# The first product of each running sum of softmax rows, on ScalarE instead of VectorE

**Trace summary.** How to read it: one execution, slowest core, us unless ns; L and a number is a source line. 1 busy time by engine, 2 the same in 40 slices (tenths; PEclk the granted TensorE clock), 3 DMA queues, 4 the chain that set the end, 5 groups by cost and what they waited for, 6 DMA issues and landing times. The chain is left out here.

```text
span 913.1 us, 14027 instructions
## 1 busy us (share of the span) xinstructions
PE 883.7 (97%) x4154; PEld 725.0 (79%) x4154; DVE 762.2 (83%) x1009; ACT 694.2 (76%) x1678; POOL 551.6 (60%) x471
## 2 busy tenths in 40 slices
PE   5999999999999999999999999999999998899998
PEld 5778888888888888887878887888888776678887
DVE  5899888888888988898889889888988997977344
ACT  3788888888888888888888888888888776653332
POOL 2566765666576657665757575657575758653223
PEclk9999999999999999999999999999999999999999
DMA  9010001000100010001000010001000000000001
GB/s 286 6 59 1 1 0 36 13 1 1 35 12 0 1 35 12 0 1 35 12 0 0 2 45 0 0 1 46 0 0 1 1 1 1 0 1 13 20 16 46
DMA packets 18296, 16.92 MB, mean 19 GB/s; under 512 B 3264, under 2 KB 17472, under 8 KB 18240
## 3 DMA queue, kind: packets, MB, share of 16 engines
q1 hardware_dynamic: 18240, 16.33, 5.8%
HBM read 14.23 MB, written 2.10 MB: 18 GB/s over the span
## 5 line engine op out<-in xcount | busy, mean ns | idle before, releaser
L762 PE MATMUL score<-qk 128*128 128x512 f32 x1536 | 404.2, 399 | 10.1 <-POOL qk L394 5.8
L1072 DVE TENSOR_REDUCE nmax<-score 128x1 f32<-128x1024 f32 x256 | 311.7, 1217 | 85.2 <-PE score L762 82.4
L762 PEld LDWEIGHTS score<-qk 128*128 128x128 f32 x1536 | 280.9, 189 | 74.3 <-ACT prob L628 9.9
L628 ACT ACTIVATE prob<-score,nmax 128x1024 f32<-128x1024 f32 x256 | 283.8, 1109 | 54.5 <-DVE nmax L1072 53.9
L1083 DVE SCALAR_TENSOR_TENSOR psumw<-prob,rz,psumw 128x1024 f32<-128x1024 f32 x224 | 315.7, 1409 | 0.2
L394 POOL TENSOR_TENSOR qk<-praw,qk 128x512 fp32r<-128x512 f32 x124 | 197.1, 1590 | 188.3 <-ACT qk L529 188.3
L406 POOL TENSOR_TENSOR attn<-attn,ysc 128x256 f32<-128x256 f32 x248 | 240.6, 973 | 69.0 <-ACT ysc L556 59.3
L526 ACT ACTIVATE praw<-proj 128x512 f32<-128x512 f32 x126 | 75.6, 600 | 63.6 <-PE proj L731 61.8
L556 ACT ACTIVATE ysc<-ybank,colsum 128x256 f32<-128x256 f32 x242 | 100.5, 469 | 10.2 <-POOL attn L406 7.7
L731 PE MATMUL proj<-hTh,wqkh 128*128 128x512 f32 x252 | 99.4, 394 | 0.2 <-ACT praw L526 0.2
L731 PE MATMUL proj<-hTh,wqkl 128*128 128x512 f32 x252 | 98.8, 392 | 0.0
(11 more groups left out here) (146 smaller groups left out, 1088.6 us busy)
## 6 DMA issues: line engine op xcount, KB each, us to landing
wraw<-in_L_attn_w_qkv SPq DMA_DIRECT2D x24, 256.0 KB, 2.8
x<-in_L_attn_x SPq DMA_DIRECT2D x4, 512.0 KB, 7.2
woraw<-in_L_attn_w_o SPq DMA_DIRECT2D x8, 256.0 KB, 2.6
out<-attn SPq DMA_DIRECT2D x16, 128.0 KB, 1.7
prob<-in_L_wmod SPq DMA_DIRECT2D x2, 512.0 KB, 6.4
wdraw<-in_L_ffn_wq_down SPq DMA_DIRECT2D x1, 704.0 KB, 4.4
attn<-in_L_ffn_wq_gate SPq DMA_DIRECT2D x1, 640.0 KB, 8.4
attn<-in_L_ffn_wq_up SPq DMA_DIRECT2D x1, 640.0 KB, 5.7
```

The costliest lines, as they stand in the source:

```text
L628: nc.scalar.activation(prob[:, t % 4, :], score[t % 2][:, :, :], ACT.Exp, bias=nmax[:, t % 4:t % 4 + 1], scale=1.0, accum_out=zsum[:, t % ...
L762: last = nc.tensor.matmul(score[buf][:, h, :], st[:, tile], mov[:, h * BANK:(h + 1) * BANK], start=n == 0, stop=n == 2)
L1072: nc.vector.tensor_reduce(nmax[:, t % 4:t % 4 + 1], score[t % 2][:, :, :], AX.XY, ALU.max, negate=True).then_inc(max_done, 1)
```

**Starting point.**

| what | value |
|---|---|
| median of 3 runs | 915.34 us |
| span of the profiled execution | 913.1 us |
| TensorE matmul, busy | 883.7 us (97%) |
| VectorE, busy | 762.2 us (83%) |
| ScalarE, busy | 694.2 us (76%) |
| GpSimd, busy | 551.6 us (60%) |
| ScalarE, busy from 420 to 520 us | 84.88 us |
| VectorE, busy from 420 to 520 us | 88.30 us |
| granted TensorE clock from 420 to 520 us | 1.00 |
| TensorE's weight loads waiting for ScalarE's exponential, 120 to 790 us | 8.0 us, 16 times |

**Task.**

```python
scores = jnp.einsum('bhqd,bhkd->bhqk', q, k) / jnp.sqrt(jnp.float32(D_HEAD))
probs = jax.nn.softmax(scores, axis=-1)
values = jnp.einsum('bhqk,bhkd->bhkd', probs, v)      # = v * probs.sum over q
values = values.transpose(0, 2, 1, 3).reshape(b, s, N_HEADS * D_HEAD)
out = jnp.einsum('bsf,fh->bsh', values, w_o)
```

**Patch.** VectorE no longer writes the first product of a unit. ScalarE writes it, as a copy with a scale per row, right after its exponential of the unit's step 2, and raises the same semaphore. The other seven steps of the sum stay on VectorE, each still waiting for the one before it.

```diff
+            def start_sums(p, t):
+
+                act.wait_ge(rz_done, p * STEPS + t + 1)
+                nc.scalar.activation(psumw[:, t // QT % 2, :], prob[:, t % 4, :], ACT.Copy,
+                                     scale=rz[:, t % 4:t % 4 + 1]).then_inc(acc_done, 1)
+
...
                     nc.scalar.activation(prob[:, t % 4, :], score[t % 2][:, :, :], ACT.Exp,
                                          bias=nmax[:, t % 4:t % 4 + 1], scale=1.0,
                                          accum_out=zsum[:, t % 4:t % 4 + 1]).then_inc(exp_done, 1)
+                    if t % QT == 2:
+                        start_sums(p, t - 2)
...
             def run_acc(p, t):
 
                 s, par, buf = t % STEPS, (t % STEPS) // QT % 2, t % 4
+                if s % QT == 0:
+                    return
                 dve.wait_ge(rz_done, p * STEPS + t + 1)
-                if s % QT == 0:
-                    last = nc.vector.tensor_scalar_mul(psumw[:, par, :], prob[:, buf, :], rz[:, buf:buf + 1])
-                else:
-                    dve.wait_ge(acc_done, p * STEPS + t)
-                    last = nc.vector.scalar_tensor_tensor(psumw[:, par, :], prob[:, buf, :],
-                                                          rz[:, buf:buf + 1], psumw[:, par, :],
-                                                          ALU.mult, ALU.add)
-                last.then_inc(acc_done, 1)
+                dve.wait_ge(acc_done, p * STEPS + t)
+                nc.vector.scalar_tensor_tensor(psumw[:, par, :], prob[:, buf, :], rz[:, buf:buf + 1],
+                                               psumw[:, par, :], ALU.mult, ALU.add).then_inc(acc_done, 1)
```

**Effect.** Change in run time: +2.2%.

The kernel with the change takes 934.57 us (median of 4 runs, 934.18 to 935.56), beside 915.14 us for the kernel before in the same comparison (914.18 to 915.52). The ratio is 1.0222, 95% interval 1.021 to 1.0234: 19.4 us slower. The profiled execution's span is 932.4 us, 19.3 us longer than before.

A forecast was written before the change was run, and what follows sets the result against it. TensorE was taken to set the pace, stalled only when ScalarE keeps a score tile: half of 32 units paying 0.9 us make 14 us, half of it kept, some 7 us, giving 922.5 us (range 914 to 932 us).

The forecast's parts named there:

- TensorE sets the pace: Where the change acts, TensorE loads weights without a gap; other engines cost time only when they keep a score tile from it.
- VectorE's time was free: Taking 32 VectorE products of about 0.75 us (24 us) away gains nothing, since the next maximum waited 1.24 us for scores.
- ScalarE's product takes 1.15 us: Each of the 32 added ScalarE activations over 128x1024 takes an estimated 1.15 us, 37 us more on ScalarE.
- the exponential of step 3 ends 0.2 us ahead of the scores of step 5: In the first unit read, slack is 0.2 us, so the extra 1.15 us stalls TensorE by about 0.9 us.
- Half of the units pay: Half of 32 units lose 0.9 us; in the next unit ScalarE idles 0.95 us after step 3's exponential, absorbing nearly all.
- the 14 us of the forecast's sum: Total TensorE stall at step 5's scores, from half of 32 units paying 0.9 us each, before any is given back.
- Half of the loss is given back: A stall lets later, existing waits for ScalarE shrink, so only half of the 14 us is kept, some 7 us.
- The other side, about 914 us: ScalarE idle time absorbs the addition in nearly every unit; not slower. Chances: faster by over 0.2% 0.13, within 0.2% 0.19.

**Why the prediction had the way right and the size wrong.**

The forecast was 922.5 us, in a range of 914 to 932 us; measured were 934.57 us, 19.4 us more than before in place of 7. Below, a unit is one head of one batch and has 8 steps, numbered from 0; four units are a pair, and there are 8 pairs. The slack of an exponential is the time from its end to the start of the scores that overwrite its input.

- *TensorE sets the pace, and pays only where another engine keeps a score tile from it.* Right. The wait of TensorE's weight loads for ScalarE's exponential in step 5 of a unit went from 2.3 to 21.7 us (100 to 850 us), 19.4 us more, and the span grew by 19.3 us.
- *VectorE's time was free.* Right. With VectorE's product cut to one column and ScalarE untouched the kernel took 913.5 us, ratio 0.999 (0.998 to 1.0).
- *ScalarE's product takes 1.15 us.* Right: 1.142 us. The Trainium skill (ScalarE: Activation LUTs, Rules for kernel authors) budgets about 0.3 us and 0.83 ns per element for an activation with a pointer as its bias; for 1024 elements that is an estimate of 1.15 us, and by that rule, though the pointer here is the scale, the trace agrees.
- *In the unit read, the exponential of step 3 ends 0.2 us ahead of the scores of step 5, so such a unit loses about 0.9 us.* Right in kind, and 0.2 us short: the first unit of a pair grew by 1.10 us. The main cause of the measured time is this one: the product stands on ScalarE between the exponentials of steps 2 and 3, and what it takes beyond the slack of the second one goes to TensorE. With the same load put on ScalarE as a dead copy in 28 of the 32 units, and the product that counts written there by VectorE as before, the kernel took 935.06 us.
- *Half of the units pay.* Wrong. Two neighbouring units were read, and the second, in which ScalarE idled 0.95 us behind that exponential, was taken to stand for every other one. The slack there is 1.62 us, but in the four units of a pair it is 0.24, 1.62, 0.05 and 0.53 us, and three of them pay: 1.10, 0.01, 1.04 and 0.55 us, 2.70 us in a pair (pairs 1 to 6). With the change in the second and fourth units alone, the half that was to pay nothing, the kernel took 919.22 us against 914.55 us, and all of the added time in each of pairs 1 to 6 lay in the fourth. In place of the 14 us of the forecast's sum, the four slacks of the kernel before give 8 pairs times 2.6 us, 21 us. That this lies near the measured 19.4 us is in part luck: the 19.3 us by which the span grew are 3.4 us in pair 0, 2.70 us in each of pairs 1 to 6 and 0.6 us in the last pair, less 0.9 us by which pair 0 began earlier.
- *Half of the loss is given back, since later waits for ScalarE shrink.* Wrong, and as large a miss as the count of units: it took 7 us from the sum. In pairs 1 to 6 the waits of step 5 grew by 2.67 us a pair and the pair by 2.70 us, so nothing was given back; the waits for the exponential in step 2 were 2.5 us in all before and 2.8 us after. In the last pair some other waits shrank, as in its step 7 from 2.5 to 1.7 us. The trace of before had shown that there was little to shrink: all waits of weight loads for the exponential were 8.0 us from 120 to 790 us.
- *The other side, about 914 us: the product falls into ScalarE's idle time.* It did not happen at that place. It does in the second unit of pairs 1 to 6 (24.23 us before, 24.24 us after), and nearly so with the same load moved ahead of step 7, where it cost 0.62 us a pair in place of 2.79 us.

VectorE waited 77.0 us for the scores from 120 to 790 us before the change, so it was not saturated (us in total, times, longest us):

```profile
DVE nmax L1072 <- PE score L762: 77.0, 122, 3.7
```

The Trainium skill (Perfetto Trace Analysis, Optimizing Scalar/DVE Operations) says that offloading some work to ScalarE may make sense "if DVE is saturated"; that condition was not met here, and the move cost 2.2%.

What stays open is why the same load ahead of step 7 costs even 0.62 us a pair. Two of TensorE's waits for ScalarE are longer there, each by 0.3 us a pair: for its copy of the projection in the first unit (0.09 to 0.41 us), and for the exponential ahead of the scores of step 5 in the third (0.24 to 0.57 us); no run took these waits away. Open too is why the last pair grew by 0.6 us where the six before it grew by 2.70 us each, and why in pair 0 the second unit, which pays nothing in pairs 1 to 6, grew by 1.76 us.

**What to carry to other kernels.**

An engine that is busy for 85% of the time cannot be counted on for the other 15%: at the place where work is added, take the slack of the result that the bottleneck needs next, in every unit that differs, and sum what exceeds it. Give back part of such a stall only where the trace has later waits that it can eat. Before work is moved into an idle gap, look also at when its input is ready: with the product placed at the top of step 2 the kernel took 925.5 us. In the third unit ScalarE had 0.93 us of idle time there before; the product waited 0.93 us for its reciprocal, and TensorE stood twice, for 0.70 and 0.67 us.

**What the runs showed that I had not expected.**

The same 1.14 us of work on the same engine cost between 0.01 us and 1.10 us from one unit of a pair to the next (pairs 1 to 6), while ScalarE's share of busy time rose only from 76% to 78% of the span. VectorE's 23.7 us less of work, on the other hand, brought nothing: its idle time ahead of the maximum grew from 85.2 to 125.3 us, and with VectorE's product cut to one column alone, the kernel took 913.5 us beside 914.55 us.
